# A causal layer and six local layers: one program without the meeting of all engines between them

**Profile.** One profiled execution on the slowest core, in us unless ns is written; L12 is line 12 of the kernel. 1 busy time (PEld: TensorE's weight loads), 2 busy tenths in 40 slices (PEclk: granted clock), 3 DMA queues, 4 the chain that ended last, 5 costly groups with the idle time before them and its releaser, 6 DMA issues.

```text
span 4250.1 us, 149231 instructions
## 1 busy us (share of the span) xinstructions
PE 3830.6 (90%) x62848; PEld 3010.7 (71%) x62848; DVE 3340.6 (79%) x6090; ACT 3331.8 (78%) x5141; POOL 2868.8 (67%) x2624
## 2 busy tenths in 40 slices
PE   7887456656886999999999999999999999999998
PEld 5666345545664677777777777777777777777787
DVE  5765989993565988888888888888888888888884
ACT  4664788884554889888888888888888888888885
POOL 1121888883445888777777777777777777777773
PEclk9999777887998999999999999999999999999999
DMA  2000000000000011111111111111111111111111
GB/s 67 3 3 2 1 1 1 1 1 30 3 3 23 12 27 27 37 32 27 24 38 33 25 25 27 37 31 27 24 38 34 24 27 25 36 22 25 29 24 38
DMA packets 191912, 96.89 MB, mean 23 GB/s; under 512 B 167888, under 2 KB 180880, under 8 KB 191120
## 3 DMA queue, kind: packets, MB, share of 16 engines
q1 hardware_dynamic: 191248, 87.34, 9.2%
HBM read 23.89 MB, written 2.10 MB: 6 GB/s over the span
## 4 chain that ended last, share of the span: by engine, by line
PE 75%; ACT 7%; POOL 6%; DVE 5%; issue 5%; POOLq 0%; ACTq 0%; DVEq 0%
PE ps L1357 16%; PE ps L1345 9%; PE ps L1293 8%; PE ps L1294 8%; PE ps L1323 7%; PE ps L1302 4%; PE ps L1334 3%; PE ps L1412 3%; PE ps L1393 3%; PE ps L1401 3%; PE ps L377 2%; PE ps L1313 1%; ACT arena L539 1%; PE ps L426 1%; PE ps L352 1%
## 5 line engine op out<-in xcount | busy, mean ns | idle before, releaser
L1640 POOL TENSOR_TENSOR arena<-arena 128x1024 f32<-128x1024 f32 x384 | 910.0, 2370 | 37.0 <-DVE arena L1546 31.1
L1659 POOL TENSOR_TENSOR arena<-arena 128x1024 f32<-128x1024 f32 x192 | 365.0, 1901 | 596.0 <-DVE arena L1574 596.0
L1646 POOL TENSOR_TENSOR arena<-arena 128x1024 f32<-128x1024 f32 x384 | 726.3, 1902 | 5.1 <-ACT arena L1448 5.0
L1357 PEld LDWEIGHTS ps<-arena 128*128 128x128 f32 x6144 | 713.7, 192 | 20.3 <-issue 3.2
L1357 PE MATMUL ps<-arena 128*128 128x128 f32 x6144 | 717.1, 275 | 0.0
L1545 DVE TENSOR_TENSOR arena<-ps,arena 128x1024 f32<-128x1024 f32 x384 | 468.4, 1220 | 200.7 <-ACT arena L1432 200.0
L1546 DVE TENSOR_TENSOR arena<-ps,arena 128x1024 f32<-128x1024 f32 x384 | 466.1, 1214 | 0.0
L227 POOL TENSOR_SCALAR arena<-arena 128x2 f32<-128x2 f32 x256 | 72.8, 284 | 575.5 <-DVE arena L221 564.5
L1554 DVE TENSOR_REDUCE arena<-arena 128x32 f32<-128x2048 f32 x192 | 436.9, 2276 | 0.2 <-issue 0.2
L1293 PE MATMUL ps<-arena 128*128 128x512 f32 x768 | 415.8, 623 | 3.2 <-DVE arena L1546 1.7
L1458 ACT ACTIVATE arena<-ps 128x1024 f32<-128x1024 f32 x192 | 196.6, 1024 | 280.7 <-PE ps L1334 280.7
(11 more groups left out here) (251 smaller groups left out, 8747.5 us busy)
## 6 DMA issues: line engine op xcount, KB each, us to landing
arena<-arena SPq DMA_DIRECT2D x96, 256.0 KB
arena<-arena SPq DMA_DIRECT2D x480, 32.0 KB
arena<-in_dWqk SPq DMA_DIRECT2D x12, 512.0 KB, 5.9
arena<-arena SPq DMA_DIRECT2D x96, 64.0 KB
arena<-arena SPq DMA_DIRECT2D x96, 63.5 KB
arena<-in_dWvT SPq DMA_DIRECT2D x6, 512.0 KB, 4.0
arena<-in_dWo SPq DMA_DIRECT2D x6, 512.0 KB, 4.8
arena<-arena SPq DMA_DIRECT2D x192, 0.2 KB
```

What stands on the lines that cost most here:

```text
L1357: i = pe.matmul(p[:, 0:128], o[:, u, c, :], w[:, u, c, :], start=(u == c == 0), stop=(u == 1 and c == 7))
L1640: pool.tensor_tensor(a1[:, half], a1[:, half], T2[:, half], ALU.add).then_inc(*radd[g].up())
L1646: pool.tensor_tensor(a3, a3, bc(ss[:, 16 * g:16 * g + 16], 2, 64), ALU.mult).then_inc(*nrm[g].up())
```

**Timings so far.**

- time, median of 3 runs: 4255.42 us (4249.62 to 4256.01)
- profiled execution: 4251.45 us, span 4250.1 us
- PE busy: 3830.6 us (90%)
- PEld busy: 3010.7 us (71%)
- DVE busy: 3340.6 us (79%)
- ACT busy: 3331.8 us (78%)
- POOL busy: 2868.8 us (67%)
- the chain that ended last: PE 75%; ACT 7%; POOL 6%; DVE 5%; issue 5%

**Reference program.**

```python
x = x + norm(L0_attn(norm(x)))      # a: low-rank causal attention, MLP
x = x + norm(L0_ffn(norm(x)))       # b: product keys, experts
x = x + norm(L1_attn(norm(x)))      # c
x = x + norm(L1_ffn(norm(x)))       # d

def L1_attn(x):                     # 16 heads of 8
    q, k, v = heads(x @ Wq), heads(x @ Wk), heads(x @ Wv)
    scores = where(causal, q @ k.T / sqrt(8), -inf)
    return merge(softmax(scores) @ v) @ Wo + bo

def L1_ffn(x):
    for i in range(6):              # 16 heads of 64, windows of 32
        q, k, v = split(shift_tokens(x) @ Wqkv[i])
        q, k = rotary(l2norm(q) * qs[i]), rotary_inverse(l2norm(k) * ks[i])
        x = local_attention(q, k, v) @ Wo[i] + x     # own window and the one before
        hg = layernorm(shift_tokens(x)) @ W1[i] + b1[i]
        x = a(hg) * gelu(gate(hg)) @ W2[i] + b2[i] + x
    return x
```

**Change tried.** Phases c and d no longer run one after the other but as two `Stage`s of one program. `together` gives every piece of both a time, by a line for each stage (start, period, and an offset for each engine), sorts the pieces of both on each engine by it, deals out the PSUM slots over both, and issues. By these lines each engine has all its pieces of c ahead of those of d, but for `early` (constants and rotary tables of layer 0 on DVE and POOL). The `fence()` ahead of d is gone. In its place the engines wait, each ahead of the first piece of d that writes on memory of c, for the last probabilities to be used (`done[0]`) or for the last batch of c to be finished (`done[1]`), and `sh` of batch b waits for c's batch b alone (`done[2]`). For that the buffers of d are laid out anew, with the same numbers and sizes. The fold of layer 0 moves from ahead of the first tile to key 8539, just ahead of `p` of tile 0 (8542). The copy of d's mask moves from the end of phase a to the start of b. Semaphores are handed out from a common list of spare ones. Phases a and b, and the order of the pieces within d, otherwise stay.

```diff
+Stage = namedtuple("Stage", "order when takes programs")
+
+def together(C, stages):
+    C.psum = Slots(4)
+    for e in range(5):
+        line = sorted(((st.when[e](x[0]), i, x) for i, st in enumerate(stages) for x in st.order), key=lambda y: y[0:2])
+        if e == 0:
+            for _, i, x in line:
+                stages[i].takes(*x)
+        emits = [st.programs[e]() for st in stages]
+        for _, i, x in line:
+            emits[i](*x[1:])
+
+def clock(start, period, ahead):
+    return [lambda key, a=a: start + period * (key - a) / 1000 for a in ahead]
...
@@ phase_attention
+    tag, when = ("a", clock(0, 22.4, (0, 0, 0, 0, 0))) if first else ("c", clock(0, 19.1, (0, 240, 278, -339, 0)))
...
+    done = None if first else (S.pp_ps.at(NB), S.x0.at(NB), lambda b: S.x0.at(b + 1))
+    return Stage(order, when, takes, (pe_program, act_program, dve_program, pool_program, sp_program)), done
...
@@ phase_d
-    C.fence()
-    C.top = K.base
...
-    order += [(-4000 + n, piece, 0, 0) for n, piece in enumerate(("wv0", "wv1", "we0", "we1"))]
+    order += [(LAYER[piece] - 7000, piece, 0, 0) for piece in ("wv0", "wv1", "we0", "we1")]
+    order += [(-4000, "early", 0, 0), (TILE["halo"] - 5, "freeP", 0, 0), (TILE["qT"] - 5, "freeA", 0, 0), (1000 + TILE["ro0"], "freeD", 0, 0),
+              (BATCH["xd"] - 700, "endP", 0, 0), (TILE["PT"] - 50, "endA", 0, 0), (15000, "endD", 0, 0)]
...
+    tag, when = "d", clock(346, 14.78, (59, 103, 17, -905, 59))
...
             if piece == "sh":
-                if l:
-                    pe.wait_ge(*S.xxf.at(m - NB + 1))
+                pe.wait_ge(*(S.xxf.at(m - NB + 1) if l else done[2](b)))
...
@@ act_program
+            if piece == "freeA":
+                act.wait_ge(*done[0])
+            if piece == "endA":
+                act.wait_ge(*done[1])
...
@@ dve_program
+            if piece == "early":
+                for c in SC:
+                    dve.memset(c[:, :, 1], 1e-24).then_inc(*S.step_dve.up())
+                dve.wait_ge(*S.step_dve.now())
+            if piece == "freeD":
+                dve.wait_ge(*done[0])
+            if piece == "endD":
+                dve.wait_ge(*done[1])
+                for F in FB:
+                    dve.memset(F[4][64:128, 2, :], 1.0).then_inc(*S.fone.up())
...
@@ pool_program
+            if piece == "early":
+                for s in XS:
+                    i = pool.memset(s[:, 0:33], 0.0)
+                i.then_inc(*S.zeroed.up())
+                pool.wait_ge(*L.ld_rope.at(16))
+                tables(0)
+            if piece == "freeP":
+                pool.wait_ge(*done[0])
+            if piece == "endP":
+                pool.wait_ge(*done[1])
+                for w in XW:
+                    i = pool.memset(w[:, 0, 0:2, :], 0.0)
+                i.then_inc(*S.zeroed.up())
+                for F in FB:
+                    pool.memset(F[2][0:1, 0, 64:128], 0.0).then_inc(*S.zeroed.up())
...
@@ network
-        phase_attention(C, K, la, True)
+        together(C, [phase_attention(C, K, la, True)[0]])
         phase_b(C, K, lb)
-        phase_attention(C, K, lc, False)
-        phase_d(C, K, load_d(C, K), DEPTH, out)
+        C.give([*la.L, *lb.L])
+        second, done = phase_attention(C, K, lc, False)
+        top = C.top
+        ld = load_d(C, K)
+        C.top = top
+        together(C, [second, phase_d(C, K, ld, DEPTH, out, done)])
```

More of the change, by code:

```diff
@@ L139, in __init__ @@
         self.pairs = [self.slots[3][:, 0:512], self.slots[3][:, 512:1024]]
-        self.handles, self.held = [], []
+        self.spare, self.held, self.made = [], [], 0
+        self.psum, self.holders = None, {}
         self.phase_end, self.phases = ctx.enter_context(nc.semaphore("phase_end")), 0
@@ L157, in sb, with give, signals @@
         return a
[L159 to L162, removed]
-        names, S = " ".join(names).split(), []
[L164 to L170, removed]
+    def give(self, signals):
+        self.spare += [(x.h, x.base + x.n) for x in signals if x]
+    def signals(self, *names, without="", apart=False):
+        if not apart:
+            self.give(self.held)
+            self.held = []
+        names, S = " ".join(names).split(), []
+        for name in names:
+            if name in without.split():
+                S.append(None)
+                continue
+            if not self.spare:
+                self.spare.append((self.ctx.enter_context(self.nc.semaphore(f"s{self.made}_{name}")), 0))
+                self.made += 1
+            h, base = self.spare.pop(0)
+            S.append(Signal(name, h, base))
+        self.held += [x for x in S if x]
         return namedtuple("Signals", names)(*S)
@@ L176, in loads, with claim @@
         return namedtuple("Loads", names)(*[Signal(n, self.ctx.enter_context(self.nc.semaphore(n)), 0) for n in names])
+    def claim(self, tag, what, n):
+        before = self.psum.before((tag, what, n))
+        for free in self.holders[before[0]](*before[1:]) if before else ():
+            self.pe.wait_ge(*free)
+        return self.slots[self.psum.slot((tag, what, n))]
     def fence(self):
@@ L295, in phase_attention, with takes @@
                  "ctx": 2718, "out": 2878, "st3": 2898, "n4": 2935, "st4": 3050}
-    order = [x[1:] for x in sorted((1000 * b + t, piece, b) for piece, t in PLACE.items() for b in range(NB))]
+    order = sorted((1000 * b + t, piece, b) for piece, t in PLACE.items() for b in range(NB))
+    tag, when = ("a", clock(0, 22.4, (0, 0, 0, 0, 0))) if first else ("c", clock(0, 19.1, (0, 240, 278, -339, 0)))
+    due = when[1]
     empties = {"h": ["hT"], "qkv": ["kq", "vd"], "m": ["mT"], "pp": ["co"], "O": ["ctx"], "c": ["cT"], "w": ["out"],
                "z": ["zT"], "m1": ["gel"], "m2": ["mo"]}
[L300 to L304, removed]
+    def takes(key, piece, b):
         if piece in ("s0", "s1", "s2", "g0", "g1", "g2", "g3"):
             by = "sx" if piece[0] == "s" else "e"
-            bufs.take((piece + "a", b), 1000 * b + PLACE[by + piece[1] + "a"])
-            bufs.take((piece + "b", b), 1000 * b + PLACE[by + piece[1] + "b"], bufs.slot((piece + "a", b)))
+            C.psum.take((tag, piece + "a", b), due(1000 * b + PLACE[by + piece[1] + "a"]))
+            C.psum.take((tag, piece + "b", b), due(1000 * b + PLACE[by + piece[1] + "b"]), C.psum.slot((tag, piece + "a", b)))
         if piece in empties:
-            bufs.take((piece, b), 1000 * b + max(PLACE[x] for x in empties[piece]))
+            C.psum.take((tag, piece, b), due(1000 * b + max(PLACE[x] for x in empties[piece])))
+        if piece in ("prep0", "prep1", "prep2"):
+            C.psum.take((tag, piece, 0), -1000)
     last_e = max((f"e{v}{half}" for v in range(4) for half in "ab"), key=lambda x: PLACE[x])
@@ L319, in phase_attention, with holds @@
         freed[f"g{v}a"], freed[f"g{v}b"] = [ex[v][0]], [ex[v][1]]
+    def holds(what, b):
+        return [S.wgt.at(int(what[4]) + 1)] if what[0:4] == "prep" else [free.at(b + 1) for free in freed[what]]
+    C.holders[tag] = holds
     def ps(what, b):
-        return C.slots[bufs.slot((what, b))]
+        return C.slots[C.psum.slot((tag, what, b))]
     def rows(r):
@@ L328, in claim @@
         def claim(what, b):
[L329 to L335, removed]
+            return C.claim(tag, what, b)
         def banks(piece, b):
@@ L475, in mlp, with prepare @@
                 i.then_inc(*S.m2_ps.up())
-        if first:
+        def prepare(piece):
+            if piece != "prep0":
+                return
             pe.wait_ge(*L.ld_ut.at(16))
@@ L498, in pe_program, with emit @@
             pe.wait_ge(*K.masks.at(1))
-        for piece, b in order:
+        def emit(piece, b):
+            if first:
+                prepare(piece)
             unit(piece, b)
@@ L502, in pe_program @@
                 mlp(piece, b)
+        return emit
     def act_program():
@@ L778, in pool_program, with sp_program @@
                 pool.tensor_tensor(B.h, B.h, bc(bo, 1, 2), ALU.add).then_inc(*S.hb.up())
[L779 to L786, removed]
+        return emit
+    def sp_program():
+        return lambda piece, b: None
+    if first:
+        order = [(-5000 + n, what, 0) for n, what in enumerate(("prep0", "prep1", "prep2"))] + order
+    done = None if first else (S.pp_ps.at(NB), S.x0.at(NB), lambda b: S.x0.at(b + 1))
+    return Stage(order, when, takes, (pe_program, act_program, dve_program, pool_program, sp_program)), done
 def phase_b(C, K, V):
@@ L1189, in tile @@
                 pool.tensor_tensor(last, last, T.cs, ALU.add).then_inc(*ls[t].up())
+        pool.wait_ge(*K.ld_d.at(16))
+        pool.tensor_copy(K.maskd, K.stage_d)
         pool.memset(cthr, 7.5 * LN2)
@@ L1201, in phase_b, with phase_d @@
     pool_program()
-def phase_d(C, K, W, depth, out):
+def phase_d(C, K, W, depth, out, done):
     nc, d, sb = C.nc, C.d, C.sb
@@ L1219, in phase_d @@
         "radd_q radd_k nrm_q nrm_k halo pn frs tab ers zeroed",
-        "xw0 xw1 fs0 fs1 fs2 stored")
```

(67 more changed lines are left out.)

**Estimate beforehand.** PE was taken to bound the kernel from about 1440 us, DVE the filling just before. An 11.2 us earlier start less 1 us gave 10.2 us off 4255.4; allowing for run spread, the forecast was 4244.5 us, range 4238 to 4251.

**Outcome.** About level: a run takes 0.17% less time than it did.

| | before | after |
|---|---|---|
| time, median of 20 runs | 4254.6 us (4249.6 to 4260.4) | 4246.94 us (4240.87 to 4251.77) |
| ratio, 95% interval | | 0.9983 (0.9976 to 0.9989) |
| profiled execution: time, span | 4251.45, 4250.1 us | 4240.87, 4239.5 us |
| PE, DVE, ACT, POOL busy | 3830.6, 3340.6, 3331.8, 2868.8 us | 3830.5, 3339.7, 3333.3, 2871.4 us |

The kernel became 7.7 us faster by the medians (0.18%, or 0.17% by the ratio; the interval is 4.7 to 10.2 us). No engine has less work. The profiled execution after is the fastest of its 20 runs, so its single time is not the measure of the gain.

What follows compares the result with a forecast made beforehand.

Steps and rivals of the forecast that it cites:

- The steady state does not move: In d from about 1440 us, PE-bound with unchanged piece order: no gain there, only from the filling starting earlier.
- The head start at VectorE's first rotary product: At the start of d: DVE's first rotary product starts at about 1339.4 instead of 1350.56 us, 11.2 us earlier.
- VectorE carries the head start through the filling: While d's pipeline fills: DVE, busy 9.86 of 10 us, is the limit and carries the 11.2 us forward.
- The fold's new place: Just ahead of tile 0's transposed probabilities: 3.41 us on PE and two ACT evictions, mostly in PE's holes, cost 1 us.
- The sum: Over the whole kernel: 11.2 - 1 = 10.2 us off 4255.4 us.
- the chance of 0.66: For the whole kernel: chance of being faster by over 0.2%, under 4246.9 us; within 0.2% had 0.30.
- The 0.7 us taken off: In the whole time: forecast set at 4244.5 us because three earlier runs spread over 6.4 us, median near their top.
- The strongest way to the slower side: In d: fold and evictions stall PE and ACT, new waits and buffer places slow each layer; about 4262 us, slower chance 0.04.
- the wait at the meeting: Between c and d: PE ends c's last matmul at 1333.65 us but starts the fold only at 1342.23, after POOL.
- the fold ahead of the transpose: On PE before d's first transpose: the fold takes 3.41 us, and moving it back lets the transpose come earlier.

Runs made afterwards that it cites:

- second comparison: The unedited changed kernel timed again against the kernel before, on one chip: 4245.4 us, ratio 0.998 (0.9971 to 0.9989).

**Why the prediction was nearly right.**

The measured outcome is a gain of 7.7 us (4254.6 to 4246.94 us; ratio 0.9983, interval 0.9976 to 0.9989). **Its main cause** is that the local layers' first transpose follows the causal layer's last matmul by 0.22 us instead of 12.31 us, so that the pipeline of the local layers fills earlier and TensorE is saturated earlier. That takes both parts of the change, no meeting of all engines and no fold of the local layer's weights ahead of the first transpose. With both put back the kernel took 4253.65 us, against 4255.1 us of the kernel before timed with it (ratio 0.9995, interval 0.9986 to 1.0004): 6.2 of the 7.7 us are gone, and the 1.5 us that are left cannot be told from nothing.

1. *The steady state does not move; the gain is the head start of the filling.* Right in the main. Counted from the causal layer's last matmul, the 17th tile of the local layers came at 309.8 us before and 299.5 us after, 10.3 us earlier, and the end 11.4 us earlier (2916.8 against 2905.4 us). The other 1 us or so is not head start: the stretch behind that tile took 2605.2 and 2605.8 us in two profiles of the changed kernel and 2606.6 to 2607.6 us in three of the kernel before.
2. *The head start at VectorE's first rotary product is 11.2 us.* Right in size: that product came 17.30 us behind the last causal matmul before and 6.23 us after, 11.1 us less. One part of the way was mis-sized: the product was to be ready 5.0 us behind the transpose, and then to wait for the causal layer's last statistics. The first projections took 2.08 us for two matmuls where they had taken 1.13, so it was ready only at 1340.38 us, 6.0 us behind the transpose (1334.37 us). The statistics ended at 1340.21, so the two limits nearly met, and the slower projections cost only 0.2 us. That the one hid the other is luck; the prediction did not see it.
3. *VectorE carries the head start through the filling.* Nearly right. Between the first profiles of the two kernels it shrank from 11.1 us at the first rotary product to 10.3 us at the 17th tile. Of the 0.8 us, 0.6 were gone by the 13th product of this kind (1408.47 us before, 1398.87 us after), just ahead of the fold's new place: counted from the last causal matmul, the head start was 10.5 us there.
4. *The fold's new place costs about 1 us.* Too much. The fold took 3.63 us of TensorE at 1400.09 us and two evictions of 1.0 us, while the chain of waits ran through VectorE without a break (1400.00 to 1407). It is not on the path, and of the head start at most 0.2 us (10.5 to 10.3) is lost there.
5. *The sum, 10.2 us, and the time, 4244.5 us.* The direction and the range of 4238 to 4251 us held, but the size was 2.5 us too large, and the chance of 0.66 for a gain above 0.2% leaned on it: the measured gain is 0.17%. A second comparison gave 8.7 us (4.7 to 12.3). The 0.7 us taken off because the first three runs of the kernel before lay high was right: their 4255.42 us became 4254.6 over 20 runs. What came out smaller is not the head start, which the profiles show at 10.3 us by the 17th tile, but what it is worth in the time of the kernel. It isn't a cost of the new layout or of the earlier phases that the runs can show: the kernel before reached the last causal matmul at 1333.3, 1337.2 and 1342.2 us in three profiles, the changed one at 1334.2 and 1335.9, and with both edits taken back the rest of the change was 1.5 us faster than the kernel before, not slower. Chance alone hardly explains the missing 2.5 us: the first interval reaches 10.2 us, but an estimate from the times of both comparisons' runs together is a gain of 8.0 us, between 6.5 and 9.5. The profiled executions don't show the loss. They lie under their medians, by 6.1 and 2.7 us for the changed kernel (4240.87 and 4242.73 us) and by 3.1 us for the kernel before (4251.45 us); and by the three profiles of the kernel before against the two of the changed one the local layers ended 11 to 15 us earlier. What the executions that were not profiled lose stays open.
6. *The strongest way to the slower side, a filling that doesn't keep the head start and a slower steady state, 4262 us.* It did not happen. Both profiles of the changed kernel have the local layers' end at 2905.4 and 2905.5 us behind the last causal matmul.

The prediction told the wait at the meeting (8.6 us) and the fold ahead of the transpose (3.4 us) as two things taken away one behind the other. In the profiles their prices do not add up. With the meeting put back alone the kernel took 4250.96 us, and with the fold put first alone 4253.16 us, 4.0 and 6.2 us above the changed kernel, while both together cost 6.7 us. Counted by the gains over the kernel before, as timed together with each, it is 3.5, 5.7 and 6.2 us, and intervals of 3 to 4 us to either side leave the sum of the times unsure. The profiles are clearer: the first rotary product came 9.6 and 10.4 us later with one of the two, and 13.5 with both, not 20.0. Either one alone keeps the first projections behind GpSimd's last causal normalization: the meeting because everyone waits for it, the early fold because ScalarE may not write the folded weights over the causal layer's memory before it (ScalarE waited 9.77 us for GpSimd, and the projections 6.79 us for ScalarE). In this layout, moving the fold is what makes the removal of the meeting worth its time; an early fold that writes on memory of its own was not tried.

**What to carry to other kernels.**

Here a meeting of all engines cost TensorE the tail of the engines behind it (8.6 us, the last normalizations on VectorE and GpSimd), and only then began the first steps of the next phase, 5.0 us from transpose to rotary product. When it is taken out, follow the first pieces of the next phase through each engine's own order: one early piece that writes on memory still in use holds everything behind it on its engine, and here brought nearly the whole meeting back (4253.16 us against 4254.6 us before and 4246.94 us after). A piece that isn't needed until later may cost next to nothing in a stretch where another engine is the limit: the fold, 3.63 us of TensorE, took at most 0.2 us there. Where a gain is 0.2% of the time, count it from a common event in the trace, but don't take one profile's difference for the median's.

**What was not expected of the hardware.**

- The first projections of the local layers met TensorE's lower clock in seven of the eight profiles. Two matmuls with 512 columns took 2.08 us there and 1.13 us in the first profile of the kernel before. The granted clock from 1330 to 1350 us was 0.91 and 0.83 in the two profiles of the changed kernel, 0.74 in the first of the kernel before, 0.57 with the meeting put back, and 0.60 with both put back; these are mixes of 1.2 and 2.4 GHz. It is not simply the idle time just ahead: TensorE had stood still for 8.59 us ahead of the fold in the one profile whose projections ran at full speed, and for 0.92 us ahead of the projections of 2.08 us in the changed kernel. The windows of the kernel with the meeting put back (length; PE, PEld, DVE, ACT and POOL busy; granted clock):

```profile
1330.00:1350.00 20.00, 8.71 (x23) 4.60 (x24) 2.78 (x14) 2.42 (x5) 5.76 (x9) 0.57 0.02 7
```

  of the changed kernel, and of its second profile:

```profile
1330.00:1350.00 20.00, 14.81 (x42) 7.05 (x42) 10.62 (x21) 7.68 (x12) 11.83 (x12) 0.91 0.00 0
1330.00:1350.00 20.00, 16.43 (x66) 8.08 (x57) 9.91 (x20) 6.25 (x9) 10.44 (x11) 0.83 0.00 0
```

  The Trainium skill, page "TensorE: Matmul & The Clock Gate", section "What's actually happening", says that "the default state is throttled, and activity releases the throttle". The first two windows agree with it: 8.71 us busy of 20 and a clock of 0.57, against 14.81 us and 0.91. The third, 16.43 us and 0.83, shows that the busy time of such a window alone doesn't tell its clock.
- The kernel before reached the first rotary product 2.2 us later where its fold, transposes and projections met the lower clock (19.5 against 17.3 us behind the last causal matmul), and the 17th tile 2.9 and 3.7 us later (312.7 and 313.5 against 309.8 us). In the changed kernel slow projections were in both profiles, and hidden for the most part behind VectorE's last causal statistics (first rotary product at 6.2 and 6.5 us).
- The three layers ahead of the local ones took 1333.3, 1337.2 and 1342.2 us to the last causal matmul in three profiles of the kernel before. The last two are of one chip and are 5 us apart, in a stretch that ends before the change acts at all; the gain looked for is not much wider.
